# A cross-attention and mixture-of-experts kernel: the exponential of the router's logits between the two halves of the attention's exponentials instead of ahead of both

## The chip, the cores and the metric

The kernel runs on one core of a Trainium2 chip. A core has five engines, each with a queue of its own that it works off in order: TensorE (PE) multiplies matrices, VectorE (DVE) and ScalarE (ACT) work element by element, GpSimd (POOL) does what is left and issues indirect transfers, and SyncE (SP) here only issues transfers. Engines wait for each other through semaphores. The metric is the time of one execution on the device in microseconds (us).

## What is computed

The input `x` has 8 sequences of 512 tokens with 256 features. First comes a gated cross-attention, then a gated layer of experts to which each token is routed. Cut to what matters:

```python
x = x + tanh(g_xattn) * xattn(layernorm(x), ctx, ctx, mask)   # 16 heads of 16 features
h = layernorm(x)
logits = h @ router_w + router_b                              # 8 experts
probs = softmax(logits)
top_w, top_idx = top_k(probs, 2)
comb = sum(top_w[..., None] * one_hot(top_idx, 8), axis=1)
for e in range(8):                                            # up: 1024x256, down: 256x1024
    out = out + comb[:, e:e+1] * (gelu(h @ up[e].T) @ down[e].T)
x = x + tanh(g_ffn) * out
```

The softmax over a token's 8 logits is computed as exp(logit - max), divided by its sum. Its exponential is the instruction that this change moves.

## The kernel before, in words

**Stages.** A start reads the weights and finds which keys the mask leaves; with these inputs few keys are left, and the short form of the attention runs ("few"). It works on one sequence of 512 tokens at a time, 8 rounds in all: `few_body` is written out for rounds 0 and 1, is a loop for rounds 2 to 6, and `few_last` is round 7. After it come the experts: tiles of 256 tokens through two matrix products, with POOL adding their results to the output by indirect transfers.

**A round.** Round b computes scores (`st`) for sequence b, their exponentials into `prob` (L686, eight instructions of 128x512: four in `few_exps(.., 0)`, four in `few_exps(.., 1)`), numerator and denominator of the softmax, and the attended values `OT_r`. In the same round the engines also prepare sequence b+1 (normalised input `xn`, its transpose `xt_r`, the projection `qb_r`, and the maxima `MX` of its scores), and finish sequence b-1: the output projection (`wo_r`), the residual into `x1` (DVE L1724), the second layernorm, the transpose `x2t`, the logits on PE, and on DVE `choose`, which picks two experts for each token. One round later again, `rank` on PE (a product of the choice `Cb` with a triangular matrix) and `place` on DVE turn the choice into slots, and POOL scatters the rows to `routed`.

**The hand-over at the logits.** `choose` is the last thing that DVE does in a round. It adds the bias to the logits (L1531), takes their maximum (L1534), subtracts it (L1536) and raises the semaphore `log_in`. ACT's `exp_logits` (L617) waits for `log_in`, computes a 128x32 exponential and raises `log_exp`. DVE stands at `log_exp` until then, and goes on with the sum (L1538), sixteen more small instructions up to `Cb` (L1562), which PE's `rank` waits for, and three more. Then its next round begins, with the residual (L1724).

**The end of a round on ACT.** ACT copies the maxima (`copy_max`, L691, into `MS_r`), computes the logits' exponential (L617), and begins the next round with the eight exponentials L686. On PE the scores `st` of a half need twelve products of `KD4_r` with `qb_r` and four of `max_w_r` with `MS_r`, so they are complete shortly after the copy of the maxima. PE's next work, the output projection of the sequence before (`proj 0`), goes into bank 1, which the second exponential must have read. After it PE transposes one half of `xn`, does `rank`, transposes the other half, and does `proj 1`.

**A bank that both use.** The logits lie in bank 3, and so does one of the four score tiles of the next round. PE therefore can't begin the scores before DVE has read the logits (L1531).

**The addition on POOL.** Once a round POOL adds the gated bias to `xres` (L1987, 128x1024), as soon as `xres` has landed. In the trace this falls near the end of a round. In the last round a second such addition follows, to `xn`.

Logits' exponentials are counted here from 0: number n belongs to sequence n, and `exp_logits(n)` stands at the end of round n+1. Numbers 0 to 5 are issued in `few_body`, 6 and 7 in `few_last`.

Of the kernel before, what the change touches and what calls it, by code (L numbers as in the profile page):

```python
# [15 lines left out]
B, S, D = 8, 512, 256  # L16
# [93 lines left out]
def xattn_moe(nc, t):  # L110
# [3 lines left out]
    with ExitStack() as ctx:  # L114
# [233 lines left out]
        def has(b, far):  # L348

            return not isinstance(b, int) or 0 <= b + far < B  # L350
# [185 lines left out]
        def _(act):  # L536
            def normalise(k, x_, dst, rows=range(QT)):
                for q in rows:
                    ins = nc.scalar.activation(dst[:, q, 0:D], x_[:, q, :], ACT.Identity, scale=nw[:, 1, k, q:q + 1], bias=nw[:, 4, k, q:q + 1])  # L539
                return ins  # L540
# [31 lines left out]
            def split(w, items):  # L572

                for item in items:
                    kind, m = item
                    bank = ps[:, WORK + w.bank(item), :]
                    if kind == "q":
                        ins = hi(w, item, qb[:, 0, m, :], bank, bq[:, m:m + 1])
                    elif kind == "k":
                        ins = hi(w, item, kb[:, 0, m, :], bank, bk[:, m:m + 1])  # L580
                    else:
                        ins = hi(w, item, (xt if kind == "xt" else ct)[:, 0, m, :], bank)
                    ins.then_inc(s["hi_done"], 1)
# [25 lines left out]
            def copy_x2t(w):  # L609
                for k in range(2):  # L610
                    item = ("x2t", k)
                    act.wait_ge(full[w.bank(item)], w.before(item) + 1)
                    nc.scalar.activation(x2t[:, k, :], ps[:, WORK + w.bank(item), :], ACT.Copy).then_inc(free[w.bank(item)], 1)

            def exp_logits(n):
                act.wait_ge(s["log_in"], n + 1)
                nc.scalar.activation(lg[:, 1, :, :], lg[:, 0, :, :], ACT.Exp).then_inc(s["log_exp"], 1)  # L617
# [56 lines left out]
            def few_normalise1(n):  # L674

                act.wait_ge(s["scaled"], n)
                normalise(0, xin, xn).then_inc(s["xn_done"], 1)

            def few_exps(b, w, m):

                if m == 0 and has(b, -1):
                    act.wait_ge(full[w.prev.bank(("den",))], w.prev.before(("den",)) + 1)
                for p in range(4):
                    item = ("st", m, p)
                    act.wait_ge(full[w.bank(item)], w.before(item) + 1)
                    nc.scalar.activation(prob[:, m, p, :], ps[:, w.bank(item), :], ACT.Exp, scale=SCALE).then_inc(free[w.bank(item)], 1)  # L686

            def copy_max(w):
                item = ("max",)
                act.wait_ge(full[w.bank(item)], w.before(item) + 1)  # L690
                nc.scalar.activation(MS[:, :], ps[:, w.bank(item), :], ACT.Copy).then_inc(free[w.bank(item)], 1)  # L691

            def copy_num(w, m):
                item = ("num", m)
                act.wait_ge(full[w.bank(item)], w.before(item) + 1)
                nc.scalar.activation(num_s[:, m, :], ps[:, w.bank(item), :], ACT.Copy).then_inc(free[w.bank(item)], 1)

            def copy_den(w):
                item = ("den",)
                act.wait_ge(full[w.bank(item)], w.before(item) + 1)  # L700
                nc.scalar.activation(den_s[:, :], ps[:, w.bank(item), :], ACT.Copy).then_inc(free[w.bank(item)], 1)

            def widen(w, m):

                if m == 0:
                    act.wait_ge(free[w.bank(("den_t",))], w.before(("den_t",)) + 1)
                nc.scalar.activation(inv_wide[:, m, :, :, :], inv[:, :, m, :].unsqueeze(3).to_broadcast([P, QT, 8, DH]), ACT.Copy).then_inc(s["inv_wide"], 1)

            def attended(w, m):

                item = ("inv", m)
                act.wait_ge(free[w.bank(item)], w.before(item) + 1)
                nc.scalar.activation(OT[:, 0, m, :], att[:, m, :], ACT.Copy).then_inc(s["ot_hi"], 1)

            def few_normalise2(n):

                act.wait_ge(s["scattered"], 16 * 8 * n + 16)
                act.wait_ge(s["scaled"], n + 3)
                normalise(1, x1, pay).then_inc(s["xn2_done"], 1)
# [5 lines left out]

            def few_body(b, w):
                few_exps(b, w, 0)
                few_exps(b, w, 1)
                split(w, [("xt", 0), ("xt", 1)])
                if isinstance(b, int):  # L730
                    high_first(range(2 * b, 2 * b + 2))
                copy_num(w, 0)
                split(w, [("q", 0), ("q", 1)])
                copy_num(w, 1)
                copy_den(w)
                few_normalise1(b + 2)
                widen(w, 0)
                widen(w, 1)
                if has(b, -1):
                    few_normalise2(b - 1)  # L740
                    copy_x2t(w)
                attended(w, 0)
                attended(w, 1)
                copy_max(w)
                if has(b, -1):
                    exp_logits(b - 1)

            def high_first(parts):
                act.wait_ge(s["w_dma"], 32)
                for j in parts:  # L750
                    nc.scalar.activation(w_part(0, 0, j), w_raw(j), ACT.Copy).then_inc(s["w_first"], 1)

            def few_last(w, w_end):
                few_exps(B - 1, w, 0)
                few_exps(B - 1, w, 1)
                copy_num(w, 0)
                copy_num(w, 1)
                copy_den(w)

                widen(w, 0)  # L760
                widen(w, 1)
                act.wait_ge(s["scaled"], B + 1)
                normalise(1, x1, pay_last, range(2))
                attended(w, 0)
                attended(w, 1)
                normalise(1, x1, pay_last, range(2, QT)).then_inc(s["xn2_done"], 1)
                high_x(0)
                copy_x2t(w)

                act.wait_ge(s["scattered"], 16 * 8 * (B - 2) + 16)  # L770
                act.wait_ge(s["scaled"], B + 2)
                normalise(1, x1, pay, range(1))
                exp_logits(B - 2)
                normalise(1, x1, pay, range(1, QT)).then_inc(s["xn2_done"], 1)
                copy_x2t(w_end)
                exp_logits(B - 1)
                for p in range(4):
                    gelus(0, p, EARLY_UP[p])
                high_x(1)
                tile(1, 0, 0, True)  # L780

            def high_x(n):
                act.wait_ge(s["xt_full"], n + 1)
                nc.scalar.activation(xet[:, 0, :, :], ps[:, 5, :].rearrange("p (k n) -> p k n", k=2), ACT.Copy).then_inc(s["xt_hi"], 1)  # L784

            def gelus(T, p, bank):
                act.wait_ge(s["up_full"], 4 * T + p + 1)
                act.wait_ge(s["down_done"], 4 * T + p + 1)
                nc.scalar.activation(hr[:, 0, p, :], ps[:, bank, :], ACT.Gelu)  # L789
                nc.scalar.activation(hf[:, p, :], ps[:, bank, :], ACT.Gelu).then_inc(s["act_f"], 1)  # L790

            def tile(T, e, par, split):
                for p in range(4):
                    gelus(T, p, UPB[p])
                    if split:
                        if p == 0:
                            act.wait_ge(s["w_dma"], 32 * e + 64)
                            act.wait_ge(s["down_done"], 4 * T + 4)
                        nc.scalar.activation(w_part(1 - par, 0, p), w_raw(p), ACT.Copy).then_inc(s["w_hi"], 1)
                high_x(T + 1)  # L800

            both(act, lambda: rounds(act, few_prologue, few_body, few_last), lambda: batches(act, prologue, body, tail))


# [1381 lines left out]
```

## Time and profile before

| | us |
|---|---|
| median of 3 runs | 708.58 |
| lowest, highest | 708.39, 708.97 |
| the profiled execution, its own time | 711.91 |
| its span in the trace | 710.1 |
| PE busy | 640.4 (90%) |
| DVE busy | 412.3 (58%) |
| ACT busy | 348.8 (49%) |
| POOL busy | 223.8 (32%) |

The span runs from the first to the last instruction on the core, and the execution's own time is 1.8 us longer. In the trace rounds 0 to 7 take the stretch from about 42 to 272 us, and the experts most of the rest. "Idle before" is the time an engine did nothing ahead of an instruction, and the name behind the arrow is what ended it; "issue" means that the profile shows nothing it waited for, and a name such as DVEq is an engine's sequencer.

### The profile page before, as it was taken

How to read it: one execution, taken by the hardware profiler on the slowest of the kernel's cores; microseconds unless marked ns; L12 is line 12 of the kernel's file. 1: busy time of each engine (PE TensorE's matmuls, PEld its weight loads, DVE VectorE, ACT ScalarE, POOL GpSimd, SP SyncE). 2: the span in 40 equal slices, each digit the busy share in tenths (PEclk: the TensorE clock that was granted, in tenths of full speed). 3: DMA queues.
4: the chain of work that ended last, by engine and by line, in shares of the span. 5: the costliest groups of instructions: out<-in, count | busy, mean ns of one | idle time of the engine just before them, and what ended most of it. 6: DMA issues, size and time to landing. Idle time of an engine off the chain costs nothing.

```text
span 710.1 us, 15340 instructions
## 1 busy us (share of the span) xinstructions
PE 640.4 (90%) x5119; PEld 578.7 (81%) x5120; DVE 412.3 (58%) x1024; ACT 348.8 (49%) x625; POOL 223.8 (32%) x180
## 2 busy tenths in 40 slices
PE   2688999989899676799999999999999999999993
PEld 1556667666566476799999999999999999999993
DVE  5757988889889887545436363363363363333331
ACT  4346747546565523554436363554363454444440
POOL 2500032424424427772313131313232222223231
PEclk9989999989999887999999999999999999999997
DMA  7441323324236216476325353335262323232232
GB/s 238 123 160 33 108 56 124 123 69 148 83 105 193 78 67 218 125 212 177 54 42 154 63 156 58 45 65 145 46 163 47 46 46 46 47 45 50 42 53 23
DMA packets 74255, 68.81 MB, mean 97 GB/s; under 512 B 27120, under 2 KB 68592, under 8 KB 74224
## 3 DMA queue, kind: packets, MB, share of 16 engines
q1 hardware_dynamic: 51616, 33.97, 17.1%
q0 software_dynamic: 14736, 21.90, 16.1%
q10 hardware_dynamic: 7872, 12.58, 5.3%
q8 instruction: 12, 0.20, 0.1%
q14 instruction: 19, 0.16, 0.1%
HBM read 39.85 MB, written 25.56 MB: 92 GB/s over the span
## 4 chain that ended last, share of the span: by engine, by line
PE 65%; DVE 17%; issue 7%; POOL 4%; ACT 3%; DMA 2%; DVEq 1%; POOLq 0%; SPq 0%; ACTq 0%
PE ps L837 61%; DVE st L1352 2%; DVE MX L1687 2%; PE ps L1277 2%; PE ps L899 2%; POOL routed L2047 2%; DMA raw<-in_mask 1%; DVE OT_r L1715 1%; DVE lg L1536 1%; POOL out_rows L2056 1%; DVE x L1724 1%; POOL routed L1995 1%; ACT xn L539 1%; ACT prob L686 1%; DVE mv L1355 1%
## 5 line engine op out<-in xcount | busy, mean ns | idle before, releaser
L837 PE MATMUL ps<-dn_r,hr_r 128*128 128x256 f32 x1728 | 222.5, 281 | 0.0
L837 PE MATMUL ps<-xet_r,up_r 128*128 128x256 f32 x1728 | 215.0, 281 | 5.4 <-issue 4.9
L837 PEld LDWEIGHTS ps<-xet_r,up_r 128*128 128x128 f32 x1728 | 207.2, 191 | 7.2 <-issue 6.7
L837 PEld LDWEIGHTS ps<-dn_r,hr_r 128*128 128x128 f32 x1728 | 209.5, 188 | 0.0
L2105 POOL DMA_INDIRECT out_rows<-ye,meta x68 | 106.9, 1572 | 280.6 <-DVE ye L1928 261.0
L1868 DVE TENSOR_TENSOR hr_r<-hf,hr_r 128x512 fp32r<-128x512 f32 x144 | 99.6, 692 | 157.1 <-ACT hf L790 157.0
L789 ACT ACTIVATE hr_r<-ps 128x512 fp32r<-128x512 f32 x144 | 86.6, 601 | 192.6 <-PE ps L837 192.5
L790 ACT ACTIVATE hf<-ps 128x512 f32<-128x512 f32 x144 | 86.2, 599 | 0.0
L1995 POOL DMA_INDIRECT routed<-pay,slot_i x56 | 54.4, 971 | 66.3 <-DVEq L1588 51.1
L1928 DVE TENSOR_SCALAR ye<-ps,meta 128x256 f32<-128x256 f32 x68 | 29.8, 480 | 53.2 <-PE ps L837 49.7
L837 PE MATMUL ps<-KD_r,qb_r 128*128 128x512 f32 x192 | 53.1, 416 | 5.0 <-issue 2.9
L837 PEld LDWEIGHTS ps<-KD_r,qb_r 128*128 128x128 f32 x192 | 35.1, 195 | 18.7 <-issue 8.4
L1987 POOL TENSOR_TENSOR xres<-xres,gbo_b 128x1024 f32<-128x1024 f32 x7 | 17.2, 2459 | 93.2 <-DMA xres<-in_x 92.9
L1687 DVE TENSOR_REDUCE MX<-ps 128x8 f32<-128x512 f32 x64 | 40.9, 678 | 0.7 <-PE ps L837 0.3
L1863 DVE TENSOR_TENSOR xet_r<-ps,xet_r 128x512 fp32r<-128x512 f32 x37 | 25.6, 691 | 19.4 <-ACT xet_r L784 19.2
L837 PE MATMUL ps<-wo_r,OT_r 128*128 128x256 f32 x192 | 29.0, 307 | 6.5 <-ACT prob L686 4.6
L837 PEld LDWEIGHTS ps<-wo_r,OT_r 128*128 128x128 f32 x192 | 26.4, 210 | 10.2 <-ACT prob L686 6.0
L686 ACT ACTIVATE prob<-ps 128x512 f32<-128x512 f32 x64 | 32.2, 628 | 4.7 <-PE ps L837 4.3
L784 ACT ACTIVATE xet_r<-ps 128x512 fp32r<-128x512 f32 x37 | 22.4, 605 | 24.3 <-PE ps L1277 24.3
L837 PEld LDWEIGHTS ps<-xt_r,wq_r 128*128 128x128 f32 x96 | 18.6, 201 | 14.1 <-issue 10.4
L837 PE MATMUL ps<-xt_r,wq_r 128*128 128x512 f32 x96 | 25.6, 419 | 3.1 <-DVE xt_r L1458 2.1
L539 ACT ACTIVATE xn<-xin,nw 128x256 f32<-128x256 f32 x36 | 18.7, 590 | 15.9 <-DVE nw L1375 15.8
(186 smaller groups left out, 664.4 us busy)
## 6 DMA issues: line engine op xcount, KB each, us to landing
xe<-routed SPq DMA_DIRECT2D x35, 265.0 KB, 2.8
up_raw<-in_up ACTq DMA_DIRECT2D x6, 1024.0 KB, 6.2
dn_raw<-in_down ACTq DMA_DIRECT2D x6, 1024.0 KB, 8.8
xin<-in_x SPq DMA_DIRECT2D x10, 512.0 KB, 3.5
out_rows<-x SPq DMA_DIRECT2D x8, 512.0 KB, 6.0
xres<-in_x SPq DMA_DIRECT2D x7, 512.0 KB, 5.2
ctv_r<-ct_r SPq DMA_DIRECT2D x16, 128.0 KB
up_raw<-in_up SPq DMA_DIRECT2D x2, 1024.0 KB, 6.1
```

The costliest lines, as they stand in the source:

```text
L539: ins = nc.scalar.activation(dst[:, q, 0:D], x_[:, q, :], ACT.Identity, scale=nw[:, 1, k, q:q + 1], bias=nw[:, 4, k, q:q + 1])
L686: nc.scalar.activation(prob[:, m, p, :], ps[:, w.bank(item), :], ACT.Exp, scale=SCALE).then_inc(free[w.bank(item)], 1)
L784: nc.scalar.activation(xet[:, 0, :, :], ps[:, 5, :].rearrange("p (k n) -> p k n", k=2), ACT.Copy).then_inc(s["xt_hi"], 1)
L789: nc.scalar.activation(hr[:, 0, p, :], ps[:, bank, :], ACT.Gelu)
L790: nc.scalar.activation(hf[:, p, :], ps[:, bank, :], ACT.Gelu).then_inc(s["act_f"], 1)
L837: return pe.matmul(o, a, b_, start=start, stop=stop, skip_group_check=True)
L1687: v.tensor_reduce(MX[:, q, :].rearrange("p (g r) -> p g r", r=32)[:, :, 2 * m:2 * m + 2], bank.rearrange("p (g x n) -> p g x n", g=4, x=2) ...
L1863: v.tensor_tensor(xet[:, 1, :, :], ps[:, 5, :].rearrange("p (k n) -> p k n", k=2), xet[:, 0, :, :].bitcast(F32), ALU.subtract).then_inc(s[ ...
L1868: v.tensor_tensor(hr[:, 1, p, :], hf[:, p, :], hr[:, 0, p, :].bitcast(F32), ALU.subtract).then_inc(s["h_lo"], 1)
L1928: ins = v.tensor_scalar(ye[:, half, :], ps[:, 3 + half, 0:D], meta[:, half, bass.ds(e + 1, 1)], None, ALU.mult)
L1995: pool.indirect_dma_start(routed, bass.IndirectOffsetOnAxis(ap=slot_i[:, slots, j, q:q + 1], axis=0), src[:, q, :], None).then_inc(s["scat ...
L2105: pool.indirect_dma_start(out, bass.IndirectOffsetOnAxis(ap=meta[:, half, 0:1].bitcast(I32), axis=0), ye[:, half, :], None, compute_op=ALU ...
```

## The change

`exp_logits(n)` is taken from the end of round n+1 and stands in round n+2, between the two halves of the attention's exponentials. It concerns numbers 0 to 5; numbers 6 and 7, in `few_last`, stay where they are.

```diff
             def few_body(b, w):
                 few_exps(b, w, 0)
+                if has(b, -2):
+                    exp_logits(b - 2)
                 few_exps(b, w, 1)
                 split(w, [("xt", 0), ("xt", 1)])
...
                 attended(w, 0)
                 attended(w, 1)
                 copy_max(w)
-                if has(b, -1):
-                    exp_logits(b - 1)
...
             def few_last(w, w_end):
                 few_exps(B - 1, w, 0)
+                exp_logits(B - 3)
                 few_exps(B - 1, w, 1)
                 copy_num(w, 0)
```

No other engine's instructions move, and the number of instructions is the same. ACT's queue at the end of the loop and the start of the last round, before; L691 is the copy of the maxima, L340 the loop's own end:

```order
L691 ACTIVATE MS_r<-ps 128x512
L617 ACTIVATE lg<-lg 128x32
L340 REGISTER_ALU
L340 COMPARE_AND_BRANCH
L686 ACTIVATE prob<-ps 128x512 x8
L696 ACTIVATE num_s<-ps 128x512 x2
```

The same place after the change:

```order
L691 ACTIVATE MS_r<-ps 128x512
L340 REGISTER_ALU
L340 COMPARE_AND_BRANCH
L686 ACTIVATE prob<-ps 128x512 x4
L617 ACTIVATE lg<-lg 128x32
L686 ACTIVATE prob<-ps 128x512 x4
L696 ACTIVATE num_s<-ps 128x512 x2
```

The logits' exponential has passed four of the eight attention exponentials, and the loop's end as well. Inside the loop the changed kernel has it likewise behind the fourth L686 of a round (L685 and the REGISTER_ALU rows compute and wait on semaphores):

```order
L686 ACTIVATE prob<-ps 128x512
L617 ACTIVATE lg<-lg 128x32
L685 ISA
L686 ACTIVATE prob<-ps 128x512
L685 ISA
L686 ACTIVATE prob<-ps 128x512 x3
```

Before, no L617 stood in this part of the round; it was the last instruction of the loop's body.

## Rows read from the trace of the kernel before

**Rows 1.** Table by stretch, residual to next logits; columns start:end, length, busy time.

```profile
core 0: us, PE busy (x) PEld busy (x) DVE busy (x) ACT busy (x) POOL busy (x), PEclk, DMA share, GB/s
97.22:117.56 20.34, 20.00 (x137) 14.37 (x136) 18.80 (x57) 12.29 (x23) 7.92 (x9) 1.00 0.50 148
...
208.72:229.13 20.41, 18.92 (x122) 13.06 (x121) 19.00 (x57) 11.05 (x21) 7.86 (x9) 1.00 0.49 148
```

**Rows 2.** Waits, 119.9 to 147 us: in total, times, longest.

```profile
DVE x L1724 <- issue: 0.6, 1, 0.6
...
PE ps L837 <- DVE qb_r L1454: 0.6, 1, 0.6
PE ps L837 <- DVE xt_r L1458: 0.6, 1, 0.6
```

**Rows 3.** Timeline of ACT, second boundary; columns start, length, instruction, idle before.

```profile
119.93 0.23 ACT L617 ACTIVATE lg<-lg 128x32 f32<-128x32 f32 x1 [1.27 <-DVE lg L1536]
120.37 4.03 ACT L686 ACTIVATE prob<-ps 128x512 f32<-128x512 f32 x8 [0.21 <-PE ps L837]
```

**Rows 4.** Timeline of DVE at the same boundary.

```profile
118.14 1.76 DVE L1536 TENSOR_TENSOR lg<-lg,l 128x32 f32<-128x32 f32 x1
120.19 0.19 DVE L1538 TENSOR_REDUCE l<-lg 128x4 f32<-128x32 f32 x1 [0.30 <-ACT lg L617]
...
123.32 0.19 DVE L1562 TENSOR_TENSOR Cb<-lg 128x32 bf16<-128x32 f32 x1
...
124.80 0.69 DVE L1724 TENSOR_TENSOR x<-ps,xres 128x512 f32<-128x512 f32 x1 [0.59 <-issue]
```

**Rows 5.** Timeline of PE at rounds 0 and 2, and ACT's first attention exponential.

```profile
42.80 0.44 PE L837 MATMUL ps<-MS_r,max_w_r 32*128 32x512 f32 x4
43.23 4.03 ACT L686 ACTIVATE prob<-ps 128x512 f32<-128x512 f32 x8 [0.65 <-PE ps L837]
...
118.76 0.46 PE L837 MATMUL ps<-MS_r,max_w_r 32*128 32x512 f32 x4
...
121.50 1.69 PE L837 MATMUL ps<-wo_r,OT_r 128*128 128x256 f32 x12 [1.28 <-ACT prob L686]
```

**Rows 6.** Timeline of ACT and DVE at the first and third boundaries.

```profile
92.64 0.19 DVE L1538 TENSOR_REDUCE l<-lg 128x4 f32<-128x32 f32 x1 [0.29 <-ACT lg L617]
94.01 4.03 ACT L686 ACTIVATE prob<-ps 128x512 f32<-128x512 f32 x8 [1.39 <-PE ps L837]
...
148.22 0.19 DVE L1538 TENSOR_REDUCE l<-lg 128x4 f32<-128x32 f32 x1 [0.29 <-ACT lg L617]
149.58 4.03 ACT L686 ACTIVATE prob<-ps 128x512 f32<-128x512 f32 x8 [1.39 <-PE ps L837]
...
153.85 0.69 DVE L1724 TENSOR_TENSOR x<-ps,xres 128x512 f32<-128x512 f32 x1 [1.61 <-PE ps L837]
```

**Rows 7.** Timeline of DVE and POOL ahead of the third boundary.

```profile
143.82 3.44 DVE L1715 TENSOR_TENSOR OT_r<-att,OT_r 128x512 fp32r<-128x512 f32 x2
...
144.31 2.39 POOL L1987 TENSOR_TENSOR xres<-xres,gbo_b 128x1024 f32<-128x1024 f32 x1 [6.99 <-DMA xres<-in_x]
```

**Rows 8.** Timeline of PE and DVE at the fourth and the last boundary.

```profile
175.45 0.46 PE L837 MATMUL ps<-MS_r,max_w_r 32*128 32x512 f32 x4
176.75 0.19 DVE L1538 TENSOR_REDUCE l<-lg 128x4 f32<-128x32 f32 x1 [0.29 <-ACT lg L617]
...
230.32 0.46 PE L837 MATMUL ps<-MS_r,max_w_r 32*128 32x512 f32 x4
231.72 0.19 DVE L1538 TENSOR_REDUCE l<-lg 128x4 f32<-128x32 f32 x1 [0.30 <-ACT lg L617]
...
232.15 2.04 DVE L1542 TENSOR_TENSOR lg<-lg,l 128x32 f32<-128x32 f32 x1
```

**Rows 9.** Table by stretch where PE's granted clock was half; it stands before DMA share.

```profile
92.00:95.00 3.00, 3.00 (x28) 2.43 (x32) 2.33 (x13) 1.22 (x4) 0.00 (x0) 0.50 0.03 5
147.00:153.00 6.00, 5.52 (x40) 4.34 (x41) 4.08 (x22) 3.65 (x9) 0.00 (x0) 0.50 0.00 0
```

## The prediction, made before the changed kernel had run

> **What bounds the kernel now.** The page gives PE 90% of the span, but that is an average over two different parts. The experts, from about 272 us on, are PE's, and the change doesn't touch them. The rounds have to be read by stretch, and the first question is which engine has no room there. The table by stretch from a round's residual (L1724) to its next logits (L1531) [rows 1] has the same length twice, 20.34 and 20.41 us, whether PE is busy for 20.00 us or for 18.92. So PE has over a microsecond to spare without the stretch getting shorter. DVE shows 18.80 and 19.00 us of work and no instruction there that is long idle. The waits confirm it [rows 2]: from its restart at 120.19 us on, DVE's longest wait in the round is 0.6 us, in front of the residual, and that is issue, not another engine. PE in the same round waits for DVE twice, 0.6 us each. DVE's chain, in the order written, is therefore the length of a round, and what delays DVE delays the kernel. ACT is half idle.
>
> The moved instruction sits on that chain, though it runs on ACT. DVE hands over at L1536, and ACT's L617 starts at 119.93, takes 0.23 us, and DVE goes on at 120.19 [rows 3, 4]. The hand-over costs DVE 0.3 us now. On the other side, ACT idles 1.27 us in front of L617 and starts the attention's exponentials only at 120.37 [rows 3], and PE idles 1.28 us for them in front of the projection [rows 5]. This is what the edit takes away. The question is only whether anybody needs it.
>
> **What goes.** ACT no longer stands at `log_in`, so the exponentials start when the scores are there. The nearest case without L617 ahead is round 0: products with `MS_r` start at 42.80, exponentials at 43.23, 0.43 us later [rows 5]. At the second boundary the products start at 118.76 [rows 5], so the exponentials start at 119.19 in place of 120.37. PE's projection then starts about 1.2 us earlier. This gain is real for ACT and PE and, since DVE sets the length, worth nothing to the end. Its bounds are 0 and the waits themselves (first rival).
>
> **What comes.** DVE now stands at `log_exp` until four attention exponentials and L617 are done. Eight take 4.03 us [rows 3], and one of 128x512 takes 0.63 us by its group on the page, so they start (4.03 - 0.63) / 7 = 0.486 us apart. With E for the start of the first, L617 starts at E + 1.94, ends at E + 2.17, and DVE's L1538 follows 0.03 us later, as in rows 3 and 4: **E + 2.20**. Queued behind L1538 on DVE are the rest of `choose`, the residual, `place`, and all the rest of the round. On PE `rank` waits for `Cb` (L1562), with the second transpose, `proj 1` and the next products behind it. POOL's scatter waits for `place`. The six moved exponentials one by one:
>
> - Number 0. E is 94.01, as the scores came late there, and stays so. L1538 moves from 92.64 [rows 6] to 96.21: +3.57.
> - Number 1. 119.19 + 2.20 = 121.39 against 120.19 [rows 4]: +1.20.
> - Number 2. 149.58 + 2.20 = 151.78 against 148.22: +3.56. But here DVE waited for PE in front of the residual, which came 5.63 us after L1538 [rows 6], against 4.61 us at number 1 [rows 4]. These 1.02 us absorb part: +2.54.
> - Number 3. 175.45 + 0.43 + 2.20 = 178.08 against 176.75 [rows 8]: +1.33.
> - Number 4. Built like number 3, taken at the same +1.33.
> - Number 5, in the last round. 230.32 + 0.43 + 2.20 = 232.95 against 231.72 [rows 8], +1.23. But the third instruction behind it, L1542, took 2.04 us, to 234.19 [rows 8], where the same kind takes 0.19: it was held by POOL's addition to `xn`. Starting 1.2 us later it would still be inside that hold: 0, with 1.2 as the other end.
>
> Sum: 3.57 + 1.20 + 2.54 + 1.33 + 1.33 + 0 = **10.0 us**, all on DVE's chain, with nothing of it behind other work as rows 2 show no wait to fill.
>
> **A term that the trace shows only nearby: PE's clock.** PE's projection will run early and then stand at `rank`. At number 1 it starts near 120.4, takes 1.69 us [rows 5], and four transposes follow, for which I put 0.5 us. That is 122.6, while `Cb`, at 123.32 + 0.19 + 1.20, comes at 124.7. A wait of 2.1 us. The rows with waits of that size that PE has now are those ahead of the first and third boundary, where it stood for the logits' bank, and behind them the granted clock is 0.50, the lower level of 1.2 GHz, for 3 and 6 us [rows 9]. At half speed PE falls 1.5 to 3.0 us behind. Its cover is the two waits of 0.6 us [rows 2]. What is left for DVE is 0.3 to 1.8 us at each of four boundaries (numbers 0, 1, 3, 4; at number 2 the slow projection fills the wait). That bounds the term at 0 (the clock stays up) and 7.2 us. I take 0.5 each, **2.0 us**, near the low end, as the first stretch of rows 1 held 20.34 us with PE busy nearly throughout.
>
> **The POOL addition.** It decides how dear a boundary is. Where it begins during L1715, it holds that pair: 3.44 us at 143.82, with the addition at 144.31 [rows 7], for two instructions of the size of L1724, 0.69 us each [rows 4], so 2.1 us of hold. The bank of the logits then comes free late, and the scores with it. Call this the dear kind (numbers 0 and 2). Where it begins later, it holds L1536, 1.76 us in place of 0.19 [rows 4], 1.6 us of hold (numbers 1, 3 and 4). Before, both kinds cost nearly the same. After the change the hold of L1536 lies inside the wait for the exponentials, the hold of L1715 doesn't. A boundary that turns dear costs 3.6 - 1.3 + 2.1 - 1.6 = 2.8 us, and one that turns cheap gives it back. When `xres` lands hangs on transfers that the change doesn't order, so I keep the kinds as they are and let the range hold one turn down and two up. The Trainium skill, SBUF — State Buffer, section "Who interferes with whom", says that a DVE instruction with two SBUF inputs contends with a GpSimd instruction that reads SBUF; this trace agrees, as L1542 is held (2.04 us) and the reduction L1538 ahead of it isn't (0.19 us) [rows 8].
>
> **The rivals.** *PE gains.* If the rounds were PE's, the removed waits would count: about 1.2 us at each of numbers 1, 3 and 4 and some 0.6 in the last round, 4.2 us, and the time would be 704.4. It decides where DVE has over 1.2 us of idle between L1538 and the next logits; rows 2 show 0.6, of issue. Chance 0.03. The Trainium skill, Perfetto Trace Analysis, "Optimization Strategies", advises to work on the engine that the idle matmul engine waits for; followed to the letter it speaks for this edit, since PE's longest wait here is for ACT. *Nothing happens*: the late exponential is caught up within the round, 708.6. For it speaks that ACT is half idle, against it that DVE isn't. Chance 0.03. *Only the wait counts*: the clock stays up, and the sum is 10.0, time 718.6; or a dear boundary turns cheap as well, 715.8. Chance 0.34. *Clock as taken and kinds as before*, the forecast: 708.58 + 10.0 + 2.0 = 720.6, within some 1.5 us. Chance 0.38. *More dear boundaries or a longer slow clock*: one turned is 723.4, two 726.2, the clock's upper end 725.8. Chance 0.22.
>
> **How the numbers follow.** The terms are read from one execution of 711.91 us, 1.8 us of it outside the span of 710.1, and 3.3 us above the median of 708.58. They are differences within rounds, so I add them to the median. The likeliest is 720.6. The range goes from 714.5, one turned down with no clock loss and a microsecond for what I took from a single row, to 727.0, two turned up. A measurement of this kernel tells some 0.2% (1.4 us) from no change. Faster by more than that 0.03, within it 0.03, slower 0.94.
>
> **What would show each step.** In the changed trace L617 should start 1.9 to 2.0 us after the first L686 of each of rounds 2 to 7, ACT's wait for L1536 should be gone, and DVE's wait for L617 should go from 0.3 us to about 1.5 at the cheap boundaries and 3.9 at the dear ones. The stretch from L1724 to L1531 should stay at 20.4 us if PE isn't slowed, and be longer by what the clock costs if it is. PE's wait in front of the projection should shrink to some tenths and a new one of about 2 us appear in front of `rank`. The last round should lose nothing, with L1542 shorter by 1.2 us. I am wrong if DVE's new waits are there and the stretches get shorter by as much, or if the kinds change at most boundaries.

## The result and the profile after

| | before | changed |
|---|---|---|
| median of the runs, us | 708.78 (4 runs) | 720.15 (4 runs) |
| lowest to highest, us | 708.39 to 709.86 | 717.26 to 721.74 |
| profiled execution, us | 711.91 | 721.56 |
| its span, us | 710.1 | 719.8 |

The ratio is 1.0147 with a 95% interval of 1.0128 to 1.0166: the change costs 10.4 us, 9.1 to 11.8. The forecast was 12.0 us (720.6), of which 10.0 were DVE's wait and 2.0 the clock.

In the changed kernel's trace the lines behind the edit have numbers one higher: L1532 is the read of the logits (L1531), L1537 the held subtraction (L1536), L1539 the first instruction behind the exponential (L1538), L1563 the choice (L1562), L1716 the `OT_r` pair (L1715), L1725 the residual (L1724) and L1988 POOL's addition (L1987). L617 and L686 keep theirs.

The timeline of ACT in the changed kernel, at the first boundary (columns as in rows 3), answers to rows 3:

```profile
93.41 2.07 ACT L686 ACTIVATE prob<-ps 128x512 f32<-128x512 f32 x4 [3.24 <-PE ps L838]
95.34 0.25 ACT L617 ACTIVATE lg<-lg 128x32 f32<-128x32 f32 x1
95.45 2.08 ACT L686 ACTIVATE prob<-ps 128x512 f32<-128x512 f32 x4
```

The logits' exponential starts 1.93 us behind the first attention exponential, and has nothing to wait for any more. DVE does the waiting. Its timeline at the first boundary, and at the fifth (the counterpart of rows 4 and 6):

```profile
95.62 0.18 DVE L1539 TENSOR_REDUCE l<-lg 128x4 f32<-128x32 f32 x1 [3.87 <-ACT lg L617]
...
210.36 0.19 DVE L1532 TENSOR_TENSOR lg<-ps,rb 128x32 f32<-128x32 f32 x1
210.92 1.62 DVE L1537 TENSOR_TENSOR lg<-lg,l 128x32 f32<-128x32 f32 x1
214.24 0.19 DVE L1539 TENSOR_REDUCE l<-lg 128x4 f32<-128x32 f32 x1 [1.69 <-ACT lg L617]
```

It stood 0.3 us at each boundary before. Now it is 3.87 us where the subtraction wasn't held, and 1.69 where POOL's addition held it (1.62 us long). Behind L1539 nothing changed: up to the choice (L1563) come fourteen instructions, not the sixteen named ahead of the prediction, and they take 3.12 us here (95.62 to 98.74) and 3.13 in the kernel before (92.64 to 95.77), so the wait reaches `rank` in full. The waits of DVE and of PE in 90 to 240 us of the changed kernel (total, times, longest), which answer to rows 2 over all rounds:

```profile
DVE l L1539 <- ACT lg L617: 13.5, 5, 3.9
DVE x L1725 <- issue: 2.4, 5, 0.6
...
PE ps L838 <- DVEq L1565: 9.8, 5, 2.4
PE ps L838 <- DVEq L1534: 3.7, 2, 1.9
```

PE no longer waits for ACT's exponentials. In the same stretch of the kernel before that was its longest item:

```profile
PE ps L837 <- ACT prob L686: 4.2, 4, 1.3
PE ps L837 <- DVEq L1533: 3.3, 2, 1.8
```

These 4.2 us came off PE and it got 9.8 us in front of `rank` in their place. The stretches from residual to next logits, the counterpart of rows 1:

```profile
99.86:122.27 22.41, 19.55 (x126) 13.56 (x124) 20.88 (x57) 11.68 (x21) 10.38 (x9) 0.99 0.43 134
131.48:151.89 20.41, 18.87 (x121) 13.01 (x120) 19.01 (x57) 10.70 (x20) 8.21 (x9) 1.00 0.47 145
...
189.96:210.35 20.39, 20.18 (x122) 13.87 (x121) 18.98 (x57) 10.79 (x20) 8.25 (x9) 0.92 0.47 144
218.78:239.19 20.41, 18.93 (x122) 13.05 (x121) 19.00 (x57) 10.78 (x20) 8.29 (x9) 1.00 0.50 156
```

Apart from the first, which contains a held `OT_r` pair, they have the length they had, 20.4 us. So the whole difference lies between the logits (L1531) and the residual (L1724), and in which boundaries were dear (with a held `OT_r` pair ahead of them). From the two timelines, in us; the second half of the table is the stretch from the residual to the next logits:

| number | logits to residual, before | after | residual to logits, before | after | sum of changes |
|---|---|---|---|---|---|
| 0 | 5.61 | 8.85 | 20.35 | 22.42 | +5.31 |
| 1 | 7.23 | 9.20 | 22.39 | 20.42 | 0.00 |
| 2 | 6.66 | 9.22 | 20.41 | 20.41 | +2.56 |
| 3 | 7.05 | 8.43 | 20.41 | 20.40 | +1.37 |
| 4 | 7.00 | 8.42 | 20.42 | 20.42 | +1.42 |
| 5 | 8.55 | 8.12 | 20.83 | 20.77 | -0.49 |

The sum is 10.17 us. The first logits were read 0.60 us earlier than before, ahead of any moved instruction, which leaves 9.6 of the 9.7 us between the spans. One boundary of each kind in the changed kernel, with the stretch ahead of it, gives what a dear one costs more: 22.42 + 9.20 = 31.62 us (number 1) against 20.41 + 8.43 = 28.84 (number 3), so 2.8 us.

### The profile page after: what moved, and what is told of

It is laid out like the page before. It is cut to its first block, busy times and chain, and to the rows that moved or that the text cites. A ratio compares the mean times of both kernels' runs of the same rounds, so it can differ in the third digit from the quotient of the medians.

```text
span 719.8 us, 15340 instructions
## 1 busy us (share of the span) xinstructions
PE 642.9 (89%) x5119; PEld 580.1 (81%) x5120; DVE 409.3 (57%) x1024; ACT 348.6 (48%) x625; POOL 224.6 (31%) x180
## 4 chain that ended last, share of the span: by engine, by line
PE 64%; DVE 18%; issue 7%; ACT 4%; POOL 3%; DMA 2%; DVEq 1%; POOLq 0%; SPq 0%; ACTq 0%
PE ps L838 60%; DVE MX L1688 2%; DVE st L1353 2%; PE ps L900 2%; PE ps L1278 2%; ACT prob L686 2%; POOL routed L2048 1%; DMA raw<-in_mask 1%; DVE x L1725 1%; DVE OT_r L1716 1%; POOL routed L1996 1%; ACT xn L539 1%; POOL out_rows L2057 1%; DVE xt_r L1459 1%; DMA out_rows<-ye_early,xe_early 1%
## 5 line engine op out<-in xcount | busy, mean ns | idle before, releaser
L838 PE MATMUL ps<-KD_r,qb_r 128*128 128x512 f32 x192 | 51.6, 406 | 4.8 <-DVE qb_r L1455 2.6
L1988 POOL TENSOR_TENSOR xres<-xres,gbo_b 128x1024 f32<-128x1024 f32 x7 | 17.8, 2540 | 92.5 <-DMA xres<-in_x 92.2
L686 ACT ACTIVATE prob<-ps 128x512 f32<-128x512 f32 x64 | 32.8, 621 | 11.0 <-PE ps L838 11.0
L1864 DVE TENSOR_TENSOR xet_r<-ps,xet_r 128x512 fp32r<-128x512 f32 x37 | 25.6, 691 | 19.4 <-ACT xet_r L785 19.2
L539 ACT ACTIVATE xn<-xin,nw 128x256 f32<-128x256 f32 x36 | 18.7, 590 | 16.2 <-DVE nw L1376 16.1
```

The lines of the kernel that those rows point to most:

```text
L838: return pe.matmul(o, a, b_, start=start, stop=stop, skip_group_check=True)
L1864: v.tensor_tensor(xet[:, 1, :, :], ps[:, 5, :].rearrange("p (k n) -> p k n", k=2), xet[:, 0, :, :].bitcast(F32), ALU.subtract).then_inc(s[ ...
```

## The experiments

**How far back the exponential stands.** Three kernels are the changed one with the logits' exponential behind the first, the second or the eighth of the attention exponentials of a round, in place of the fourth. The edit, with k = 1, 2 or 8:

```diff
-            def few_exps(b, w, m):
+            def few_exps(b, w, m, put=None):
...
                     nc.scalar.activation(prob[:, m, p, :], ps[:, w.bank(item), :], ACT.Exp, scale=SCALE).then_inc(free[w.bank(item)], 1)
+                    if put is not None and 4 * m + p + 1 == k:
+                        exp_logits(put)
```

Behind the first:

> The logits' exponential stands behind the first of the eight attention exponentials in place of behind the fourth. If DVE's wait for it is the whole price, it hangs on how many exponentials of 0.486 us stand ahead: the first boundary costs 94.01 + 0.486 + 0.26 - 92.64 = 2.1 us, one boundary of the kind of the third 2.1 less the 1.0 that DVE waited for PE anyway, those where the subtraction L1536 is held cost nothing, as the exponential waits for the held subtraction until 119.93 as before. Sum 3.2 us, ratio about 1.005. Rival, the ends of the stall count and not the number of exponentials (any place behind the start of the round costs the same): 10 us, ratio 1.014. Rival, PE's removed wait is a gain: ratio below 1.

Measured: ratio 1.0022 (1.0007 to 1.0036), 1.6 us. Behind the eighth:

> The logits' exponential stands behind all eight attention exponentials. By DVE's wait: four more exponentials, 4 x 0.486 = 1.94 us more at each of the five boundaries in the loop, 9.7 us, and about as much in the last round, so 10.0 + 9.7 to 11.7 = 20 to 22 us over the kernel before, ratio 1.028 to 1.031. Rival, the price comes from the standstill as such: 10 us, ratio 1.014. Rival, PE's clock drops in its longer wait in front of the rank and adds 0.3 to 1.8 us a boundary: 22 to 31 us, up to 1.044.

Measured: 1.0274 (1.0253 to 1.0296), 19.4 us, just under the 20 to 22 expected, which lie in part inside the interval. Behind the second, run later, with the two results known:

> The logits' exponential behind the second of the eight attention exponentials. After the first the measured price was 1.5 us (ratio 1.0022), after the fourth 10.4 (1.0147), after the eighth 19.4 (1.0274). If each exponential ahead of it costs 0.486 us at each of five boundaries as soon as the exponential no longer waits for the held subtraction, the second lies 2 x 5 x 0.486 = 4.9 us below the fourth: 5.5 us, ratio 1.0078. If the price grew in proportion from nothing, it would be 4.9 to 5.2 us, 1.007, not to be told from it. If the held subtraction hides it still, as for the first, 1.5 to 2.5 us, 1.003.

Measured: 1.0080 (1.0053 to 1.0108), 5.7 us, as expected. The prices 1.6, 5.7, 10.4 and 19.4 us for 1, 2, 4 and 8 exponentials rise by 2.35 us for each between the second and the fourth and by 2.25 us between the fourth and the eighth. Five boundaries of 0.486 us are 2.43. Between the first and the second it is 4.1 us, with an uncertainty of some 2 us, so that step alone says nothing about the price of one. A fixed price of the standstill is excluded. So is a gain from PE's removed wait that would show in a round: behind the first exponential PE waited 1.3 us for ACT in 85 to 240 us, in place of 4.2, and yet the stretches from residual to logits stayed between 20.37 and 20.43 us, and at numbers 2 to 4 the residual came 7.02 to 7.17 us behind the logits, where the held boundaries of the kernel before have 7.00 to 7.23. The timelines of DVE show it instruction by instruction at boundaries where the subtraction was held, behind the first, the second and the eighth (one fence for each kernel):

```profile
144.84 0.19 DVE L1532 TENSOR_TENSOR lg<-ps,rb 128x32 f32<-128x32 f32 x1
145.40 1.63 DVE L1537 TENSOR_TENSOR lg<-lg,l 128x32 f32<-128x32 f32 x1
147.32 0.19 DVE L1539 TENSOR_REDUCE l<-lg 128x4 f32<-128x32 f32 x1 [0.30 <-ACT lg L617]
```

```profile
145.44 0.19 DVE L1532 TENSOR_TENSOR lg<-ps,rb 128x32 f32<-128x32 f32 x1
146.01 1.62 DVE L1537 TENSOR_TENSOR lg<-lg,l 128x32 f32<-128x32 f32 x1
148.35 0.19 DVE L1539 TENSOR_REDUCE l<-lg 128x4 f32<-128x32 f32 x1 [0.72 <-ACT lg L617]
```

```profile
151.15 0.19 DVE L1532 TENSOR_TENSOR lg<-ps,rb 128x32 f32<-128x32 f32 x1
...
151.72 1.63 DVE L1537 TENSOR_TENSOR lg<-lg,l 128x32 f32<-128x32 f32 x1
157.00 0.19 DVE L1539 TENSOR_REDUCE l<-lg 128x4 f32<-128x32 f32 x1 [3.65 <-ACT lg L617]
```

From the read of the logits to L1539 it is 2.48, 2.91 and 5.85 us, and 3.88 us in the changed kernel (210.36 to 214.24 above). Between two and four exponentials that is 0.485 us each, between four and eight 0.49. Behind one the wait is the old 0.30: the exponential still ends up waiting for the held subtraction, as in the kernel before, and such a boundary costs nothing. The 1.6 us of this kernel were expected as 3.2, outside the interval (0.5 to 2.6 us). The trace has one dear boundary only, the first, with L1539 at 2.94 us behind the logits in place of 1.03. The second one that was counted on, like number 2 before, didn't occur in it. At number 1 POOL's addition came so late that it missed the subtraction and held an instruction further down; there L1539 came at 2.42 us and the residual at 8.02, in place of 7.23.

**The last round alone.** Number 5 behind the fourth attention exponential of the last round, numbers 0 to 4 ahead of all eight:

```diff
             def few_body(b, w):
+                if has(b, -2):
+                    exp_logits(b - 2)
                 few_exps(b, w, 0)
...
                 copy_max(w)
-                if has(b, -1):
-                    exp_logits(b - 1)
...
                 few_exps(B - 1, w, 0)
+                exp_logits(B - 3)
                 few_exps(B - 1, w, 1)
```

> Only number 5, in the last round, stands behind the fourth attention exponential; numbers 0 to 4 stand ahead of all eight, at the head of the round. By the prediction this costs 0, as POOL's addition to xn holds DVE's instruction L1542 (2.04 us) in any case: ratio 1.000, at most 1.0017 if the addition falls elsewhere (1.2 us). Rival, that each boundary pays its wait: 1.2 us, 1.0017. Rival, PE's removed wait in front of the projections (0.69 us) counts: 0.999.

Measured: 1.0000 (0.9987 to 1.0013) in 12 runs. The rival of 1.0017 is just outside the interval. The timeline of DVE in this kernel, behind the logits read at 225.94:

```profile
230.63 0.19 DVE L1539 TENSOR_REDUCE l<-lg 128x4 f32<-128x32 f32 x1 [2.52 <-ACT lg L617]
230.85 0.18 DVE L1541 RECIPROCAL l<-l 128x4 f32<-128x4 f32 x1
231.06 0.19 DVE L1543 TENSOR_TENSOR lg<-lg,l 128x32 f32<-128x32 f32 x1
```

DVE waits 2.52 us where it waited 0.30, as the exponentials started 2.48 us behind the logits, and the instruction that took 2.04 us in the kernel before (L1542, here L1543) takes 0.19. POOL's addition to `xn` ran out while DVE stood still. The residual comes 8.81 us behind the logits, against 8.55 before: of 2.2 us more of waiting 0.3 are left.

**PE's standstill in front of the rank.** The changed kernel, with `rank` moved on PE:

```diff
-                rank(w, b - 2) if has(b, -2) else skip(w, [("rank",)])
                 turn_x(w, b + 1, 1)
                 last(("proj", 1), proj, b - 1, 1)
+                rank(w, b - 2) if has(b, -2) else skip(w, [("rank",)])
```

> The changed kernel with PE's rank behind the second transposes and the second projection, so that PE no longer stands two microseconds in front of it. If PE's clock or its standstill is part of the price (the term of 2.0 us), the kernel gets 2 us faster than the changed one: ratio to before 1.011 to 1.012 where the changed kernel has 1.0147. If only DVE's wait counts, nothing changes, 1.0147 within the spread of that kernel, and PE's wait for the choice goes to some tenths.

Measured: 1.0169 (1.0136 to 1.0202), where the changed kernel has 1.0147 (1.0128 to 1.0166). The two can't be told apart, and a ratio of 1.011 to 1.012 is outside. The waits of PE in 90 to 235 us of this kernel:

```profile
PE ps L838 <- DVE xt_r L1459: 10.6, 5, 2.3
...
PE ps L838 <- DVEq L1565: 0.7, 2, 0.3
```

The wait left `rank` and stands in front of the next work that needs something from DVE. It is DVE's lateness seen from PE, wherever PE meets it. As PE stood as long as before, this run doesn't show what the price would be without PE's standstill, and what the clock costs has to be read from the traces.

**POOL's addition out of the way.** SyncE waits in `load_x` until the normalised input is done, and `load_xres` stands behind it. Here `load_xres` and `store_x1` come first, in the kernel before and in the changed one:

```diff
                 few_keys(b + 1)
-                load_x(b + 3, x_row(b, 3))
                 if has(b, -1):
                     for i in range(2):
                         wait_reg(sp, free[w.bank(("proj", i))], w.before(("proj", i)) + 1)
                     load_xres(b)
                     store_x1(b - 1)
+                load_x(b + 3, x_row(b, 3))
```

> The kernel before, with SyncE loading xres and storing x1 ahead of the load of x, so that it no longer stands at xn_done in front of the load of xres. xres then lands during the scatter, and POOL's addition follows the scatter, at a time when DVE's long instructions read PSUM. If the held instructions (1.4 to 2.1 us a boundary) are what POOL costs, each boundary has L1538 1.03 us and the residual 5.6 us behind the logits' L1531, a round is 26.0 us where the trace of before has 27.5 on average, and with the first and last boundary the kernel is 7 to 10.5 us faster: ratio 0.985 to 0.990. Rival, the hold only moves to other instructions of DVE: ratio 1.000. Rival, the later load of x makes DVE wait: above 1.

Measured: 0.9972 (0.9957 to 0.9987), 2.0 us faster, not 7 to 10.5. The mechanism is there. A boundary of this kernel, in DVE's timeline:

```profile
170.05 0.18 DVE L1538 TENSOR_REDUCE l<-lg 128x4 f32<-128x32 f32 x1 [0.48 <-ACT lg L617]
```

With the logits read at 168.81 that is 1.24 us for L1538, and the residual follows at 5.78. From the first to the fifth logits it is 105.6 us (89.38 to 195.01), against 110.1 before (91.61 to 201.72), 4.5 us less. But in the last rounds the addition to `xn`, whose load had not moved, now met the `OT_r` pair; the timeline of DVE and POOL there:

```profile
219.96 3.43 DVE L1715 TENSOR_TENSOR OT_r<-att,OT_r 128x512 fp32r<-128x512 f32 x2
...
220.37 2.47 POOL L1987 TENSOR_TENSOR xn<-xn,gbo_b 128x1024 f32<-128x1024 f32 x1 [4.63 <-DMA xn<-in_x]
```

And PE became late for DVE. The waits of DVE in 85 to 235 us of this kernel:

```profile
DVE x L1724 <- PE ps L837: 3.4, 4, 1.7
DVE l L1538 <- ACT lg L617: 2.7, 6, 0.5
DVE MX L1687 <- PE ps L837: 1.3, 3, 1.0
```

In the five rounds from the first logits to the sixth, 26.0 to 28.3 us long, PE was busy for all but 0.3 to 3.0 us, and in the third for 25.94 of 26.19 us, where the kernel before left it 2.6 us from the fourth logits to the fifth and from there to the sixth. So PE has little room left. The expectation had counted every hold as gone and PE as never in the way.

> The same reordering on SyncE in the changed kernel. If the price of the change is DVE's wait for exponentials that start when the scores are there, then without POOL's hold the wait is the same at each boundary: L1538 3.85 us behind L1531 in place of 1.03, 2.8 us for each of five boundaries and 0 to 2.8 in the last round, so 14 to 17 us over the reordered kernel without the change, more than the 10 to 11 us that the change cost with the hold, which hid 1.6 us of it at the cheap boundaries. Over the kernel before: 5 to 8 us, ratio 1.007 to 1.011. Rival, the price is fixed and independent of POOL: 10 to 11 us over the reordered kernel.

Measured: 1.0141 (1.0115 to 1.0167). Over the reordered kernel (0.9972) that is 0.0169 or 12.0 us, between the two forecasts and, with intervals of 0.0015 and 0.0026 about the two ratios, not to be settled by the times. The traces are clearer. The wait is what was expected for an unheld boundary; here the fifth:

```profile
207.11 0.19 DVE L1532 TENSOR_TENSOR lg<-ps,rb 128x32 f32<-128x32 f32 x1
207.67 0.19 DVE L1537 TENSOR_TENSOR lg<-lg,l 128x32 f32<-128x32 f32 x1
210.99 0.19 DVE L1539 TENSOR_REDUCE l<-lg 128x4 f32<-128x32 f32 x1 [3.13 <-ACT lg L617]
```

L1539 comes 3.88 us behind the logits, against 1.24, so 2.6 us a boundary, where a cheap boundary paid 1.4 with the hold (3.88 against 2.46 at number 4). From the first to the seventh logits the pair differs by 13.1 us (176.35 against 163.23), the original pair by 10.2 (177.08 against 166.91). So the hold did hide part of the price. From logits to residual the six boundaries of the reordered pair differ by 16.1 us, inside the expected 14 to 17. The stretches from residual to logits give 2.9 us of it back, being longer in the reordered kernel without the change. That fits the waits above: there DVE waited 4.7 us for PE, and with the change 0.2 us. With one trace of each kernel, this is as far as it goes.

**Both additions out of the way.** The reordered kernel without the change, with POOL's addition to `xn` behind the residuals of the last round:

```diff
             def few_last(w, w_end):
                 pool.wait_ge(s["xlast_in"], 16)
+                pool.wait_ge(free[w.bank(("proj", 1))], w.before(("proj", 1)) + 1)
                 with_bias(xn)
```

> The reordered kernel without the change, and in the last round POOL's addition to xn waits until DVE has done the second residual of that round. In the reordered kernel this addition began during L1715 ahead of the last boundary and held the pair for 3.43 us in place of 1.28. If the hold is what it costs, 2 to 3 us go: ratio to the kernel before 0.993 to 0.995 in place of 0.9972. Rival, the scatter behind it on POOL comes late and DVE or SyncE waits for that: no gain or a loss.

Measured: 0.9930 (0.9904 to 0.9956), 5.0 us faster than the kernel before and the fastest of all that were run. The pair in front of the last boundary, and the addition, in its timeline:

```profile
221.89 1.28 DVE L1715 TENSOR_TENSOR OT_r<-att,OT_r 128x512 fp32r<-128x512 f32 x2
...
231.28 2.39 POOL L1987 TENSOR_TENSOR xn<-xn,gbo_b 128x1024 f32<-128x1024 f32 x1 [14.46 <-DVE x L1724]
```

## Why the prediction was right, and where it was not

**That DVE's chain is the length of a round: right for these two kernels.** The stretch from residual to logits was 20.4 us in the changed kernel at every boundary without a hold, as before, and so it was with the exponential behind all eight. The runs with 2, 4 and 8 exponentials ahead turn DVE's wait into the kernel's time at 2.25 to 2.35 us for each. It doesn't hold for a shorter chain: in the reordered kernel DVE waited for PE.

**What goes is worth nothing: right.** PE's 4.2 us of waits for ACT went, and no run showed a gain from it. Moving the wait that replaced them brought no gain either.

**What comes, E + 2.20: right.** L1539 came 2.21 us behind the first attention exponential at the first boundary (93.41 to 95.62). The six terms were 3.57, 1.20, 2.54, 1.33, 1.33 and 0. From logits to residual the changes were +3.24, +1.97, +2.56, +1.38, +1.42 and -0.43, a sum of 10.1 against 10.0. At number 0 L1539 did move by 3.58 us, but DVE had waited 0.56 us for PE in front of that residual, and part of that was absorbed, which the prediction allowed for at number 2 only. The second and third agree less well than the sum, which is in part luck: they came out at +1.97 for 1.20, and at +2.56 for 2.54 by another cause. The prediction kept the kinds as they were (dear at 0 and 2), and in the profiled execution they were dear at 0 and 1. Number 2 was cheap by its hold, but its scores came late, on a lower clock (below), and it cost as much. That both kinds cost nearly the same before was off as well: number 2, with the stretch of the held pair ahead of it, took 22.39 + 6.66 = 29.05 us, numbers 3 and 4 took 27.46 and 27.42. The 2.8 us for a boundary that turns dear is what the changed kernel shows.

**The last boundary at zero: right in size, and right in its cause.** The instruction was expected to be shorter by 1.2 us. It lost the whole hold of 1.8 us, but it still ended with POOL's addition (243.58 + 0.24 against 241.34 + 2.43 us). That addition began 2.14 us behind the logits, in place of 2.59, which is the -0.43 us of this boundary.

**The clock, 2.0 us: wrong, and the term that was mis-sized.** Where it had been put, behind `rank`, it measured 0. PE's waits in front of `rank` came much as forecast: four of 1.96 to 2.37 us, and one of 0.94 at number 1, where 2.1 had been worked out. But behind four of them the clock stayed at its upper level. The table by stretch for the changed kernel, behind the rank of numbers 4 and 3:

```profile
217.60:221.00 3.40, 3.34 (x33) 2.42 (x37) 2.28 (x11) 0.67 (x2) 0.00 (x0) 1.00 0.13 26
...
188.80:192.50 3.70, 3.66 (x25) 2.91 (x29) 2.60 (x11) 0.60 (x1) 0.00 (x0) 0.65 0.22 47
```

Only behind number 3 did it fall (0.65 on average over 3.7 us), and the stretch that followed was 20.39 us all the same, with PE busy for 20.18 of it. PE's work got 1.25 us longer than the 18.93 of its neighbour, less than the 1.5 to 3.0 put down for it, and its room in a stretch of 20.4 us was 1.5, not the 1.2 of two waits. With the exponential behind the eighth, PE stood 4.0 to 4.3 us in front of `rank` five times, and the clock was lower behind each of them (0.55 to 0.60 over the next 3 us). All five stretches kept 20.34 to 20.42 us; two in a row:

```profile
99.96:120.29 20.33, 20.24 (x125) 14.55 (x125) 18.80 (x57) 11.09 (x20) 7.79 (x8) 0.92 0.46 142
130.74:151.14 20.40, 20.19 (x122) 14.04 (x122) 19.00 (x57) 10.70 (x20) 8.46 (x9) 0.93 0.45 143
```

Where the clock did cost something is another place, the scores. They are complete, and the first exponential starts, 1.67 us behind the logits where the clock is up, and 2.40 us where it is at half. The table by stretch for numbers 1 and 3 of the changed kernel, logits to first exponential:

```profile
122.28:124.67 2.39, 2.10 (x20) 1.73 (x24) 0.55 (x4) 0.00 (x0) 0.00 (x0) 0.50 0.00 0
181.53:183.20 1.67, 1.67 (x24) 1.16 (x26) 1.48 (x3) 0.60 (x1) 1.67 (x1) 1.00 0.06 23
```

The prediction put the late scores down to the bank of the logits. A held pair does free the bank late, but what comes on top behind the read of the logits follows the clock. In the kernel with `rank` moved, number 4 has a held pair and PE's wait for the bank, and the clock stayed up (timeline of DVE and PE, of ACT, and the table by stretch):

```profile
204.31 3.44 DVE L1716 TENSOR_TENSOR OT_r<-att,OT_r 128x512 fp32r<-128x512 f32 x2
207.67 0.18 DVE L1532 TENSOR_TENSOR lg<-ps,rb 128x32 f32<-128x32 f32 x1
207.96 0.97 PE L838 MATMUL ps<-qb_r,KD_r 32*128 32x512 f32 x12 [1.82 <-DVEq L1534]
...
209.20 1.09 ACT L686 ACTIVATE prob<-ps 128x512 f32<-128x512 f32 x2 [2.42 <-PE ps L838]
...
207.80:209.20 1.40, 1.24 (x20) 1.10 (x24) 0.43 (x3) 0.00 (x1) 0.00 (x0) 0.98 0.00 0
```

The exponential starts 1.53 us behind the logits there. So the values of E read for numbers 0 and 2 (94.01 and 149.58, at the half clock of rows 9) held some 0.8 us of clock each, which the forecast carried under another name. In the changed kernel the clock was low at the scores three times, at numbers 0, 1 and 2. The third came on top. The table by stretch, and the timeline of DVE and ACT there:

```profile
152.00:154.30 2.30, 2.30 (x24) 1.80 (x26) 1.88 (x3) 0.60 (x1) 2.00 (x1) 0.58 0.01 4
```

```profile
151.90 0.19 DVE L1532 TENSOR_TENSOR lg<-ps,rb 128x32 f32<-128x32 f32 x1
...
154.34 2.06 ACT L686 ACTIVATE prob<-ps 128x512 f32<-128x512 f32 x4 [1.36 <-PE ps L838]
...
156.55 0.19 DVE L1539 TENSOR_REDUCE l<-lg 128x4 f32<-128x32 f32 x1 [2.50 <-ACT lg L617]
```

The clock fell while PE computed the scores, with no wait for the bank ahead of them, the exponentials started 2.44 us behind the logits, and L1539 came at 4.65 us, where the two next boundaries, of the same kind of hold, have 3.88. That is 0.8 us. In the kernel before, by the order of ACT's queue, a late score at such a boundary would have stood behind the exponential of the logits and cost DVE nothing; the change puts the scores on DVE's chain. No run shows such a boundary with and without the change.

So the step that failed was "I take 0.5 each": it is four boundaries behind `rank` at 0, and 0.8 us once, at the scores, beyond what E already held. The prediction took a duration of the low clock from the rows behind the waits for the logits' bank, and set against it a cover that was too small. Of the rivals, "only the wait counts" (718.6, 10.0 us) is nearer to the 10.4 us of the ratio than the forecast's 12.0. That the median of 720.15 lies at the forecast of 720.6 is owed in part to the medians: 11.4 us apart, with a spread of the changed kernel from 717.3 to 721.7. Steps of 2.8 us, the price of one turned boundary, would fit that spread. Whether turned boundaries make it up was not tested.

**POOL's addition: right in kind.** A hold of L1536 lies inside the new wait, a hold of the pair doesn't: 22.41 us for the one stretch with a held pair and 20.4 for the others, and 13.1 against 10.2 us for the pairs of kernels without and with the holds. In the last round of the kernel before, the reduction and the reciprocal ran at 0.19 and 0.18 us under POOL's addition, and the product of two operands in SBUF behind them took 2.04.

## What to carry to other kernels

Where two engines meet and one has to stand, ask which of the two waits lies on the chain, not which one is longer. Here the awaited instruction belonged first in its queue, even though its own engine idled for it: four exponentials ahead of it cost 10.4 us. Before a wait is traded, measure that chain between two fixed instructions of each round: where its length is the same with PE busy for 18.9 or 20.2 us of it, as here, time given to PE is worth nothing, until the chain itself gets shorter. When a hold or a wait is removed, look for the next thing that lies where it lay, as the reordered loads gave 2 us, and 5 us with the second addition moved too.

## What the runs showed of the hardware

PE at its lower clock for part of a round is not by itself a loss: three stretches with a mean granted clock of 0.92 or 0.93 were as long as those at 1.00, as PE had room for it. At the scores, which others stood waiting for, it cost 0.7 to 0.9 us a boundary (2.40 us against 1.67 and 1.53). In the changed kernel PE waits of 2.0 to 2.4 us in front of `rank` were followed by the lower clock once and by the upper one three times, so the length of such a wait did not tell which came; all five waits of 4.0 to 4.3 us were followed by the lower one. POOL's 128x1024 addition, 2.35 to 2.9 us, lengthened the DVE instruction with two operands in SBUF that it met. In the kernels before and changed that was by 1.4 to 2.2 us, but for one that began just as the addition ended (0.24 us in place of 0.19).
